# Expert tiles planned in two parts around token tile 20, and token scatters of a routing group issued in two steps

## The chip, the cores and the metric

The kernel runs on one core of a Trainium2 chip. Its time is the device time in microseconds (us). The engines are TensorE (PE, with its weight loads as PEld), VectorE (DVE), ScalarE (ACT), GpSimd (POOL) and SyncE (SP), which issues most DMAs; each works through its own list of instructions in order and waits on semaphores. GpSimd issues the indirect DMAs (scatters whose row addresses come from a tile).

## The reference, cut to what matters

B x S = 64 x 64 = 4096 tokens of width D = 128. Two attention layers follow each other (16 heads of 8), the second inside a mixture-of-experts block with 8 experts, two for each token.

```python
x = x + xattn(layernorm(x), ctx, ctx)              # first attention, with a decay by distance
src = layernorm(x)
tok = _ln(src + self_attention(src), ln1_g, ln1_b) # second attention
probs = softmax(tok @ gate_w.T + gate_b)
topv, topi = top_k(probs, 2); topv = topv / sum(topv)
for e in range(8):
    h = relu(tok @ w1[e].T + b1[e]) @ w2[e].T + b2[e]
    moe_out = moe_out + combine[:, e:e+1] * h      # combine holds topv at topi
out = x + _ln(tok + moe_out, ln2_g, ln2_b)
```

## The kernel before, in words

The tokens are 32 tiles of 128 (NT = 32). `run_attention` is called by every engine for phase 0 (first attention) and phase 1 (second); it runs a step function over k, one token tile entering per step, each engine working on tiles at fixed distances behind or ahead of k. Below, "step k" counts 32 to 63 for the tiles of phase 1 and goes on to drain the pipeline. In phase 1 VectorE takes the max of the scores (L774), subtracts it (L818), makes kx (L781), adds the residual (L734), takes its statistics (L747, L758), and makes the shift (L797) from a reciprocal root that GpSimd computes for two tiles at a time (L530, L532). ScalarE normalises the tile into `x_all` (L443). GpSimd also adds a row to `src_all` (L559). SP copies each normalised tile into its second slot (L319).

Eight steps after a tile's entry its gate logits are there (L809). Routing works on groups of four tiles, q = 0, 4, ... 28: `route_choice` is twelve dependent lines of VectorE (best and second expert), nine small matmuls count the tokens of each expert (L1130 to L1134), `route_rows` adds them to `running`, and `route_slots` gives each token its row in `packed`, a DRAM tensor with one region for each expert. The function `routing` places two lines at each of six places of VectorE's step. Then GpSimd scatters each token tile twice into `packed` (L567, 64 scatters), one tile per step, two scatters each, from step 45 on.

When all 32 tiles are routed, VectorE computes the plan of expert tiles (L849 to L872): how many tiles of 128 rows each expert has, and for each of NM = 71 expert tiles its expert (`expert_of`) and its row in `packed` (`row_of`). Only the last tile of an expert is partly filled, and the rows behind its tokens are blanked with zeros by SP (L332, 8 DMAs). PE meanwhile does 66 turns of `keep_warm` (L985, a product of no use). DVE and GpSimd apply the first norm's gain and bias to `x_all` (L892, L894, L587, L589), and DVE adds the second norm's bias to the block's input, read back by SP (L325, L887). SP waits until all 64 scatters and the blanks have landed (L341 to L343), then loads expert tiles with three in advance (L354).

The expert loop is `expert_step(k)` on every engine: transpose (L1175), three matmuls with split weights (L1184 to L1186), bias on DVE (L913), transpose (L1194), relu (L489), second product (L1209, L1210), bias and sum on DVE (L928, L940) and a scatter of the result rows by GpSimd (L597). A ring of four buffers holds results: at L936 DVE makes the scatter addresses of tile k and waits for the landing of result k-4. The experts' numbers are loaded into registers 24 at a time (`AT_ONCE`), on DVE and PE in the loop at k = 24 and 48.

The combine stage reads the results back in groups of four token tiles, scales them by the router's shares (ACT, L499), adds them (DVE, L967), normalises (statistics L972, L975, root on GpSimd, shift L949, ACT L509) and scales and adds (L955, L957).

## Time and profile before

| what | us |
|---|---|
| runs: median (lowest to highest of 3) | 615.4 (614.79 to 615.75) |
| profiled execution, its own time | 616.17 |
| its span | 614.3 |
| busy in the span: PE, DVE, ACT, POOL | 510.7, 502.7, 389.5, 320.2 |

The page cuts the span into 40 slices of 15.4 us. PE's busy tenths are 8 or 9 through both attentions, 5 and 1 in slices 23 and 24, 9 through the expert loop and 0 at the end. The second attention is from about 190 to 348 us, the gap with routing's end, plan, scatters and warm-up from 348 to 398, the expert loop from 398 to 562, and the combine stage after it. "Idle before <- releaser" in a row says how long the engine stood idle before the group and who ended it; "issue" means that nothing the profile shows was waited for.

### The profile page before, as it was taken

The page shows a single profiled execution, that of the slowest core. Times are in us where ns is not written, and L with a number is a line of the kernel's source. Part 1 is how long each engine was busy: PE and PEld are TensorE (multiplying, and loading weights), DVE is VectorE, ACT ScalarE, POOL GpSimd, SP SyncE. Part 2 cuts the span into 40 slices and gives each one's busy share as a digit, 9 for nine tenths or more (in the row PEclk, how much of TensorE's full clock was granted, in tenths as well). Part 3 has the DMA queues.
Part 4 walks back from the last instruction along what each step waited for, and adds up shares of the span by engine and source line. Part 5 has one row for each costly group of instructions (what it writes and reads, how often), then busy time and mean ns, then how long its engine had stood idle before and what let it go on. Part 6 is the DMA issues. An engine that isn't in the chain of part 4 may idle for free.

```text
span 614.3 us, 18402 instructions
## 1 busy us (share of the span) xinstructions
PE 510.7 (83%) x6168; PEld 427.7 (70%) x6168; DVE 502.7 (82%) x1399; ACT 389.5 (63%) x881; POOL 320.2 (52%) x417
## 2 busy tenths in 40 slices
PE   8999999999868999999999851999999999994000
PEld 7677777777756877777777641979989989993000
DVE  3799889998855888998899757889989998994784
ACT  3789899898725788888888630044444444441982
POOL 3498898988830112355555677724434443443321
PEclk9999999999998999999999965999999999998555
DMA  5602433322220000111111127112212221222542
GB/s 161 182 20 80 110 87 87 89 78 84 84 67 1 2 11 14 32 33 49 38 44 34 53 64 203 48 38 64 64 57 62 62 62 55 64 58 76 173 128 60
DMA packets 54682, 42.68 MB, mean 69 GB/s; under 512 B 7504, under 2 KB 48592, under 8 KB 54592
## 3 DMA queue, kind: packets, MB, share of 16 engines
q1 hardware_dynamic: 49564, 32.31, 19.2%
q0 software_dynamic: 4320, 8.89, 4.6%
q8 instruction: 53, 0.87, 0.6%
q10 hardware_dynamic: 708, 0.30, 0.2%
q14 instruction: 37, 0.30, 0.2%
HBM read 23.22 MB, written 14.07 MB: 61 GB/s over the span
## 4 chain that ended last, share of the span: by engine, by line
PE 45%; POOL 16%; DVE 13%; issue 10%; ACT 9%; DMA 4%; ACTq 1%; SPq 0%; DVEq 0%; POOLq 0%
POOL prob L575 8%; PE ps_s L1018 6%; PE ps_pt L1113 5%; PE ps_pt L1194 5%; ACT prob L428 3%; PE ps_o L1210 3%; PE ps_y L1210 3%; PE ps_s L985 3%; PE ps_s L1184 3%; POOL w_split L550 2%; PE ps_s L1185 2%; DVE prob L818 2%; PE ps_s L1186 2%; PE ps_o L1096 2%; ACT x_all L509 2%
## 5 line engine op out<-in xcount | busy, mean ns | idle before, releaser
L597 POOL DMA_INDIRECT results<-probt,xs_place x71 | 68.2, 961 | 96.8 <-DVE probt L940 90.7
L1113 PE MATMUL ps_pt<-shapes,prob 128*128 128x128 f32 x512 | 79.3, 279 | 9.2 <-ACT prob L428 6.9
L489 ACT ACTIVATE h_hi<-ps_pt 128x512 fp32r<-128x512 f32 x71 | 42.4, 598 | 50.5 <-PE ps_pt L1194 50.5
L567 POOL DMA_INDIRECT packed<-x_all,slot_u x64 | 65.8, 1027 | 16.6 <-issue 15.1
L1096 PE MATMUL ps_o<-vb,probt 128*64 128x18 f32 x2048 | 71.3, 212 | 3.1 <-ACT probt L396 1.9
L428 ACT ACTIVATE prob<-prob 128x1024 f32<-128x1024 f32 x64 | 67.9, 1061 | 8.2 <-POOL prob L575 8.1
L1018 PE MATMUL ps_s<-kx,q_sb 64*64 64x256 f32 x1024 | 70.0, 388 | 2.7 <-DVE prob L818 2.7
L1096 PEld LDWEIGHTS ps_o<-vb,probt 128*64 128x64 f32 x2048 | 65.0, 138 | 9.4 <-ACT probt L396 4.6
L396 ACT ACTIVATE probt<-ps_pt 128x1024 f32<-128x1024 f32 x64 | 65.6, 1025 | 9.0 <-PE ps_pt L1113 7.6
L575 POOL TENSOR_TENSOR prob<-prob,neg_max 128x1024 f32<-128x1024 f32 x32 | 60.9, 1903 | 20.0 <-DVE neg_max L815 20.0
L483 ACT ACTIVATE x_hi<-ps_in,columns 128x128 fp32r<-128x128 f32 x71 | 32.5, 458 | 60.3 <-PE ps_in L1175 60.3
L1113 PEld LDWEIGHTS ps_pt<-shapes,prob 128*128 128x128 f32 x512 | 58.7, 143 | 15.7 <-ACT prob L428 15.3
L530 POOL TENSOR_SCALAR rs_b<-mv_b 128x2 f32<-128x2 f32 x32 | 7.2, 224 | 93.4 <-DVE mv_b L758 93.4
L457 ACT ACTIVATE q_sb<-ps_in,bias_q,shapes 128x128 f32<-128x128 f32 x128 | 51.3, 454 | 6.5 <-PE ps_in L1109 6.5
L781 DVE SCALAR_TENSOR_TENSOR kx<-ps_qk,columns,shapes 128x512 f32<-128x512 f32 x64 | 47.5, 743 | 8.9 <-PE ps_qk L1071 4.8
L918 DVE SCALAR_TENSOR_TENSOR h_lo<-ps_pt,h_hi 128x512 fp32r<-128x512 f32 x71 | 49.0, 690 | 6.5 <-ACT h_hi L489 1.3
L774 DVE TENSOR_REDUCE neg_max<-ps_s 128x16 f32<-128x1024 f32 x32 | 39.2, 1224 | 16.3 <-PE ps_s L1018 16.3
L772 DVE TENSOR_TENSOR prob<-ps_s,decay 128x1024 f32<-128x1024 f32 x32 | 39.2, 1225 | 14.5 <-PE ps_s L1018 14.1
L913 DVE TENSOR_TENSOR probt<-ps_s,b_wide 128x512 f32<-128x512 f32 x71 | 48.3, 680 | 0.3
L1018 PEld LDWEIGHTS ps_s<-kx,q_sb 64*64 64x64 f32 x1024 | 33.8, 132 | 21.0 <-ACT q_sb L457 9.7
L1194 PE MATMUL ps_pt<-shapes,probt 128*128 128x128 f32 x284 | 42.5, 272 | 0.4 <-DVE probt L913 0.4
L1194 PEld LDWEIGHTS ps_pt<-shapes,probt 128*128 128x128 f32 x284 | 35.2, 140 | 10.2 <-DVE probt L913 0.6
(175 smaller groups left out, 1361.6 us busy)
## 6 DMA issues: line engine op xcount, KB each, us to landing
xs<-packed SPq DMA_DIRECT2D x71, 64.5 KB, 1.8
w_given<-in_expert_w SPq DMA_DIRECT2D x32, 128.0 KB, 2.6
ctx_in<-in_ctx SPq DMA_DIRECT2D x32, 64.0 KB, 3.0
b_wide<-in_b SPq DMA_DIRECT2D x32, 64.0 KB, 3.2
scratch<-res SPq DMA_DIRECT2D x32, 64.0 KB, 2.4
x_all<-x_all SPq DMA_DIRECT2D x32, 64.0 KB, 1.8
src_all<-scratch SPq DMA_DIRECT2D x8, 256.0 KB, 6.2
prob<-results SPq DMA_DIRECT2D x8, 256.0 KB, 3.0
```

The costliest lines, as they stand in the source:

```text
L396: nc.scalar.activation(probt[:, p % 2, :, :].rearrange("p h q -> p (h q)"), ps_pt[:, :], ACT.Copy).then_inc(att["pt_ready"], 1)
L428: nc.scalar.activation(a, a, ACT.Exp, scale=1.0 / ROOT).then_inc(att["probs_ready"], 1)
L457: line = nc.scalar.activation(q_sb[:, p % 4, half, :], ps_in[:, P:2 * P], ACT.Identity, bias=bias_q[:, phase, half:half + 1], scale=mask_q ...
L567: nc.gpsimd.indirect_dma_start(out=packed, out_offset=bass.IndirectOffsetOnAxis(ap=slot_u[:, c, q:q + 1], axis=0), in_=x_all[:, q, c, :], ...
L575: nc.gpsimd.tensor_tensor(a, a, neg_max[:, p % 2, :].unsqueeze(2).broadcast_to([P, H, S]), ALU.add).then_inc(att["shifted"], 1)
L597: nc.gpsimd.indirect_dma_start(out=results, out_offset=bass.IndirectOffsetOnAxis(ap=xs_place[:, p % 4, :], axis=0), in_=y_sb[:, p % 4, :], ...
L913: v.tensor_tensor(h_sb[:, p % 2, :], ps_s[:, F * (p % 2):F * (p % 2 + 1)], b1_wide[:, e, :], ALU.add).then_inc(moe["hb_ready"], 1)
L918: v.scalar_tensor_tensor(out=h_lo[:, p % 2, :], in0=ps_pt[:, F * (p % 2):F * (p % 2 + 1)], scalar=0.0, in1=h_hi[:, p % 2, :].bitcast(FP32) ...
L1018: m = nc.tensor.matmul(ps_s[q, 256 * c:256 * c + 256], q_sb[rows_of, p % 4, half, q], kx[rows_of, p % 3, :, q], start=True, stop=True)
L1096: m = nc.tensor.matmul(ps_o[64 * b:64 * b + 64, h * VW:(h + 1) * VW], probt[:, p % 2, h, 64 * b:64 * b + 64], vb[:, p % V_RING, b, h, :, : ...
L1113: m = nc.tensor.transpose(ps_pt[:, h * P:(h + 1) * P], prob[:, p % 2, 2 * h:2 * h + 2, :], ident[:, :])
L1194: m = nc.tensor.transpose(ps_pt[:, F * (p % 2) + c * P:F * (p % 2) + (c + 1) * P], h_sb[:, p % 2, c * P:(c + 1) * P], ident[:, :])
```

## The change

1. The plan is made twice by a function `plan(first, n)`, one line for each n. The first (16 lines, four at the end of VectorE's steps 63 to 66) counts only full tiles of the first T1 = 20 token tiles and gives the first N1 = 32 expert tiles. The second (17 lines) is made in VectorE's expert steps 0 to 16 and gives the other 39, with what the first has taken subtracted.
2. The expert loop starts when the first 20 token tiles are scattered and the first plan is known. SP blanks the region ends just before it loads expert tile 26, and waits for the other token tiles and the blanks before tile 32. Of the 24 scatters of token tiles 20 to 31, GpSimd issues ten before its expert loop and the rest one behind each result's scatter at p = 1 to 18 with p % 4 not 0.
3. In attention the scatters of a group are issued by four in two steps. `routing` places one line at a place, and each of its three sets of six lines spans the end of one step and the start of the next; the counting comes one step later.
4. Gain and bias of the first norm are applied by GpSimd, per tile, in attention, from `x_all` into `src_all`. The combine stage then works in `src_all`, and SP reads the block's input into `x_all` in the expert loop (one DMA each at tiles 40 to 47). VectorE's four additions to it and the shares' lines come after the expert loop.
5. Numbers are loaded by chunks of 8, 24, 24 and 15 at tiles 0, 8, 32 and 56. PE does 3 turns of `keep_warm` in each of steps 64 to 75 and 8 before the experts in place of 66.
6. In the combine stage `scale_and_add` comes two groups late in place of one, ahead of the statistics.

```diff
-AT_ONCE = 24
+CHUNKS = {0: 8, 8: 24, 32: 24, 56: 15}
+T1, N1 = 20, 32
@@ run_attention
-            for n in range(-6, NT + (14 if phase else 6)):
+            for n in range(-6, NT + (15 if phase else 6)):
@@ SP
+            def rows_blank():
+                sp.wait_ge(moe["tiles_known"], 2)
+                last = load_values(mybir.EngineType.SP, ends, 0, N_EXP, N_EXP * REGION, row_range)
+                for e in range(N_EXP):
+                    sp.dma_start(packed[bass.ds(last[e], P), :], zero_tile[:, :]).then_inc(blanked, 16)
             sp.wait_ge(moe["tiles_known"], 1)
             load_rows(0)
-            for n in range(4):
-                sp.wait_ge(packed_out[n], 2 * 16 * NT // 4)
-            sp.wait_ge(blanked, 16 * (1 + N_EXP))
+            for n in range(T1 // 4):
+                sp.wait_ge(packed_out[n], 2 * 16 * 4)
...
-                    if p > 0 and p % AT_ONCE == 0:
+                    if p == N1 - 6:
+                        rows_blank()
+                    if p == N1:
+                        for n in range(T1 // 4, NT // 4):
+                            sp.wait_ge(packed_out[n], 2 * 16 * 4)
+                        sp.wait_ge(blanked, 16 * (1 + N_EXP))
+                    if p > 0 and p in CHUNKS:
                         load_rows(p)
+                    if N1 + 8 <= p < N1 + 16:
+                        n, c = (p - N1 - 8) // 2, p % 2
+                        sp.dma_start(x_all[c * 64:c * 64 + 64, 8 * n:8 * n + 8, 0, 0:D], s_v[c, :, 8 * n:8 * n + 8, :]).then_inc(x1_read[n], 16)
@@ GpSimd, attention
-                q = k - 13 - NT
-                if phase == 1 and 0 <= q < NT:
...
+                p = k - 7
+                if phase == 1 and live(p, phase):
+                    q = p - NT
+                    pool.wait_ge(att["y_ready"], p + 1)
+                    nc.gpsimd.tensor_tensor(src_all[:, q, :], x_all[:, q, 0, 0:D], ln1[:, 0, :], ALU.mult).then_inc(moe["x_gain"], 1)
+                    pool.wait_ge(moe["x_gain"], q + 1)
+                    nc.gpsimd.tensor_tensor(src_all[:, q, :], src_all[:, q, :], ln1[:, 1, :], ALU.add).then_inc(moe["x_beta"], 1)
+                q = k - 14 - NT
+                if phase == 1 and 0 <= q < T1 and q % 4 < 2:
+                    for n in (q + q % 4, q + q % 4 + 1):
+                        for c in range(TOP):
+                            scatter(n, c)
@@ GpSimd, experts
+            later = iter([(q, c) for q in range(T1, NT) for c in range(TOP)])
+            for n in range(10):
+                scatter(*next(later))
...
+                    if p % 4 and 3 * p // 4 < 2 * (NT - T1) - 10:
+                        scatter(*next(later))
@@ VectorE
-            def routing(place, k, phase):
-                late, pair = place // 3, [2 * (place % 3), 2 * (place % 3) + 1]
-                behind = {(3, 1): 11, (0, 0): 12, (1, 0): 13}.get((k % 4, late))
+            def routing(n, k, phase):
+                k -= 1
+                behind = {2: 10, 3: 11, 1: 13}.get(k % 4)
...
+            def plan(first, n):
...
+                if n:
+                    dve.wait_ge(counter, n)
+                if n == 0 and first:
+                    line = v.scalar_tensor_tensor(out=filled[:, :], in0=running[:, :], scalar=float(1 - P), in1=region_at[:, :], op0=ALU.add, op1=ALU.subtract)
...
+                line.then_inc(moe["tiles_known"] if n == (15 if first else 16) else counter, 1)
...
-                routing(0, k, phase)
+                routing(3, k - 1, phase)
...
+                if phase == 1 and 0 <= k - 2 * NT + 1 < 4:
+                    for n in range(4):
+                        plan(True, 4 * (k - 2 * NT + 1) + n)
...
+                if 0 <= k < 17:
+                    plan(False, k)
@@ VectorE, combine
                 if g >= 1:
                     shift(g - 1)
+                if g >= 2:
+                    scale_and_add(g - 2)
...
-                if g >= 1:
-                    scale_and_add(g - 1)
+            scale_and_add(NT // COMBINE - 2)
@@ TensorE
+                if 2 * NT <= k < 2 * NT + 12:
+                    if k == 2 * NT:
+                        pe.wait_ge(att["v_ready"], 4 * NT)
+                    keep_warm(ps_in, 3)
...
-            keep_warm(ps_s, 66)
+            keep_warm(ps_s, 8)
```

## Rows read from the trace of the kernel before

**Rows 1.** Stretch: us, each engine's busy us (instructions), PE clock, DMA share, GB/s.

```profile
385.00:560.00 175.00, 170.46 (x1251) 154.87 (x1250) 157.89 (x432) 74.84 (x142) 77.19 (x74) 1.00 0.20 57
```

**Rows 2.** Chain that ended last, in the gap: start, us, what.

```profile
370.60 0.19 PE ps_qk L1130
...
379.38 2.21 issue
381.59 16.77 PE ps_s L985 x132
```

**Rows 3.** Timeline of POOL at the gap's end: start, us, instruction, [idle before <- releaser].

```profile
389.35 0.96 POOL L567 DMA_INDIRECT packed<-x_all,slot_u  x1 [0.30 <-issue]
391.81 3.23 POOL L587 TENSOR_TENSOR x_all<-x_all,rows 128x1024 f32<-128x1024 f32 x1 [1.50 <-DMA packed<-x_all,slot_u]
```

**Rows 4.** Timeline of DVE, second attention, L774 alone.

```profile
289.43 1.22 DVE L774 TENSOR_REDUCE neg_max<-ps_s 128x16 f32<-128x1024 f32 x1
...
299.01 1.23 DVE L774 TENSOR_REDUCE neg_max<-ps_s 128x16 f32<-128x1024 f32 x1 [0.66 <-PE ps_s L1018]
...
304.01 1.23 DVE L774 TENSOR_REDUCE neg_max<-ps_s 128x16 f32<-128x1024 f32 x1 [0.66 <-PE ps_s L1018]
...
310.20 1.22 DVE L774 TENSOR_REDUCE neg_max<-ps_s 128x16 f32<-128x1024 f32 x1
```

**Rows 5.** Groups by line on POOL, 268 to 348: busy us, mean ns | idle.

```profile
L567 POOL DMA_INDIRECT packed<-x_all,slot_u x31 | 30.8, 995 | 7.4 <-issue 7.4
L559 POOL TENSOR_TENSOR src_all<-src_all,row_add 128x128 f32<-128x128 f32 x15 | 6.9, 457 | 0.2
L532 POOL TENSOR_TENSOR rs_b<-rs_b,neg_half 128x2 f32<-128x2 f32 x8 | 5.8, 723 | 0.7
```

**Rows 6.** Stretches for the granted clock (the column behind POOL's).

```profile
358.00:360.00 2.00, 1.14 (x5) 0.90 (x5) 0.83 (x4) 0.87 (x3) 1.70 (x2) 0.51 0.20 66
384.00:386.00 2.00, 2.00 (x14) 2.00 (x13) 2.00 (x3) 0.00 (x0) 1.70 (x2) 0.66 0.39 105
```

**Rows 7.** Line L1175 (min/median/max ns, first to last start), then PE's timeline.

```profile
L1175 PE MATMUL ps_in<-shapes,xs x71: 270/272/332, 398.2 to 552.5; 128*128 128x128 f32 x71
...
447.18 0.27 PE L1175 MATMUL ps_in<-shapes,xs 128*128 128x128 f32 x1
...
449.35 0.27 PE L1175 MATMUL ps_in<-shapes,xs 128*128 128x128 f32 x1
...
452.34 0.30 PE L1175 MATMUL ps_in<-shapes,xs 128*128 128x128 f32 x1 [0.68 <-issue]
```

**Rows 8.** Tile results: its scatters and landings; timelines of POOL and DVE.

```profile
L597 POOL DMA_INDIRECT results<-probt,xs_place x71: 957/960/1008, 406.6 to 562.2; - x71
...
DMA to landing us min/median/max: 2.6/3.4/5.5
...
461.79 0.96 POOL L597 DMA_INDIRECT results<-probt,xs_place  x1 [1.86 <-DVE probt L940]
...
464.54 0.15 DVE L936 TENSOR_TENSOR xs_place<-xs,shapes 128x1 uint32<-128x1 f32 x1
...
562.17 0.96 POOL L597 DMA_INDIRECT results<-probt,xs_place  x1 [0.52 <-issue]
```

**Rows 9.** SP's queue, timeline; then a DMA issue row: KB each, us to landing.

```profile
380.46 5.15 SPq L332 DMA_DIRECT2D packed<-zero_tile  x8
...
xs<-packed SPq DMA_DIRECT2D x71, 64.5 KB, 1.8
```

**Rows 10.** Timeline of DVE: the moved additions, and combine.

```profile
382.44 4.63 DVE L887 TENSOR_TENSOR src_all<-src_all,rows 128x1024 f32<-128x1024 f32 x4 [2.25 <-issue]
...
569.68 0.69 DVE L967 TENSOR_TENSOR x_all<-x_all,prob 128x512 f32<-128x512 f32 x1 [8.30 <-ACT prob L499]
...
586.31 0.69 DVE L955 TENSOR_TENSOR x_all<-x_all,rows 128x512 f32<-128x512 f32 x1 [0.60 <-ACT x_all L509]
...
590.92 0.69 DVE L955 TENSOR_TENSOR x_all<-x_all,rows 128x512 f32<-128x512 f32 x1 [0.60 <-ACT x_all L509]
```

More of the change, by code:

```diff
@@ L190, in build @@
         expert_w_in = [sem(f"expert_w_in{n}") for n in range(4)]
-        packed_out = [sem(f"packed_out{n}") for n in range(NT // 8)]
+        packed_out = [sem(f"packed_out{n}") for n in range(NT // 4)]
         xs_in = [sem(f"xs_in{n}") for n in range(4)]
@@ L235, in load_experts @@
             if 0 <= k < NM:
[L236 removed]
+                values = load_values(engine, expert_of, k, CHUNKS[k], N_EXP - 1,
                                      "experts' numbers are counts of at most N_EXP - 1 terms that are 0 or 1")
```

217 lines of the change are left out of this document (119 added, 98 removed).

## The prediction

> **What bounds the kernel now.** I read four views in order. The stretches come first: attention fills TensorE to about 350 us, and the experts fill it again from 400 to 555, where it works 170.46 of 175 us [rows 1]; between them it has 1.14 of 2 us and less [rows 6]. The chain of waits says what stands there. The last group's counting matmuls run at 370.60; then VectorE makes the plan of expert tiles, 16.77 us of warm-up matmuls follow from 381.59, and the first expert tile's transpose comes after them at 398.2 [rows 2, 7]. GpSimd's rows tell that the warm-up only fills a wait: its token scatters follow each other at 1.26 us (0.96 busy, 0.30 between), the last begins at 389.35, and all have landed at 391.81, where L587 can start [rows 3]. So the limit of this gap is GpSimd's queue (24 scatters, 30 us, for tiles 20 to 31 alone), and beneath it a chain that ends at 370.6. The third view is one engine's list in attention: the max of the scores (L774) starts every 5.00 us in plain steps, yet four steps with a group's routing take 310.20 - 289.43 = 20.77 [rows 4]. The fourth is the expert loop: one tile per 2.17 us, PE full, DVE at 157.89 of 175 us, both close to the limit [rows 1, 7]. I compare everything with the profiled execution: 616.17 us around a span of 614.3, and 0.8 above the median 615.4.
>
> **Attention, routing spread.** Before, 12 dependent lines stand together in one step and 8 in the next. After, at most one line stands at a place, six in three steps of four. Plain steps leave DVE about 0.66 us idle before L774; [rows 4] show it at both. A single line between independent work costs about 0.1 us, six of them 0.6, so they fit, and a group should take 4 x 5.00 = 20.0 plus 0.2 for the counting matmuls. The saving is 0.55 us x 5 groups = 2.7 us. Bounds: 0 (the lines still delay DVE) and 3.7 (all 0.75 of each).
>
> **Attention, GpSimd.** Added are x_gain and x_beta (two 128x128 operations per tile; nearest row L559, 0.457 us). A group of four steps then holds 8 scatters of 1.26 = 10.1, two rstd pairs of about 1.0 (L532's 0.72 and its small partner) = 2.1, and 12 operations of 0.46 plus gaps = 7 at most [rows 3, 5]: 18.7 of 20.2 us. It fits, but it is nearly full. Four bunched scatters take 5.1 us and stand between a pair's variance and its rstd, 6.1 us in all; DVE asks for the rstd one step (5.00), its idle 0.66, L774's 1.2 and the kx line later, over 6.8 us after [rows 4]. I take 0; the other bound is 5 groups x 1 us = 5, which no reason excludes.
>
> **The gap.** The first 20 token tiles' scatters end while attention ends, so SP waits for them no longer. The first plan's 16 lines (20 tiles, 32 rows, so shorter than the 71 of L862) stand in the last four steps' shadow. Eight of them, 0.2 to 0.4 us each, may push the last residual by 2 us; against that the rstd of the last pair no longer waits behind a scatter (1.26), and warm PE steps save about 0.5. I take 0 for the end of the chain, bounds -1 and +2. What is late next is PE's own order: counting of the last group at 370.6 - 2.7 = 367.9 (to 368.3 with its nine matmuls), three keep_warm bursts of 3 turns, 8 expert numbers (L332's SP loads 8 in 1.1 us, PE 24 in 2.21 [rows 2], so 0.8), and 8 turns. A turn is two matmuls of 0.107 us at the full clock: 132 of them took 16.77, of which 3.8 at half (the clock row 384:386 averages 0.66, so it rose at 385.4) [rows 2, 6]. That is 17 x 0.213 = 3.6 us. The first transpose starts at 368.3 + 0.8 + 3.6 = 372.7. The clock was granted 0.51 from 358 on, though, and rose only in the stretch 384 to 386 [rows 6], after 3.8 us of dense matmuls. After the change bursts fill the steps from 64 on, but PE still waits 3 us for the last routing. I take a loss of 0.8 (half of the turns half cold), so 373.5; bounds 372.7 and 377. SP is earlier: tile 31 is normalised some 4.6 us ahead of that count (its logits and 12 choice lines of 0.22 stand between), so its copy goes by 363.3, then 8 values and four loads follow. DVE has its slots 1.3 after the count and its numbers 0.9 later: 370.5. From 398.2 to 373.5 is **-24.7 us**, the 2.7 of attention within it.
>
> The Trainium skill (TensorE: Matmul & The Clock Gate, "What's actually happening") says the array's default is the throttled state and activity releases it. The trace agrees, with 3.8 us of half clock at the head of the old warm-up; by that rule the shorter warm-up would hand the first expert steps a half clock.
>
> **Expert loop.** It takes 552.5 - 398.2 = 154.3 us, 2.17 a tile plus start and two register loads (a load of 24 makes 2.99 of 2.17; with the restart after it some 1.5) [rows 7]. Four things are added.
> (a) 24 token scatters: 10 run before the first result (364 to 376.6; the first result's scatter comes at 373.5 + 8.4 = 381.9, since 8.4 lie between 398.2 and 406.6, so they are hidden) [rows 7, 8]; 14 stand behind results of tiles 1 to 18. Now a result's scatter needs 0.96 busy and 0.52 of issue when queued [rows 8]; with a token scatter 1.48 + 1.26 = 2.74 against 2.17. Three of four steps gain 0.57 of lag. The ring has little slack: the scatter begun at 461.79 is asked for by L936 at 464.54, 2.75 later, and a landing takes 2.6 at the least, 3.4 in the median [rows 8]. So lag of more than 0.4 stops DVE, then PE: 14 x 0.57 = 8.0, less 0.4 recovered in each of four plain steps and 0.5 at the end, 5.9; I take 5.5. Bounds: 3 (issue only 0.3) and, were each landing put behind another, 24 (below).
> (b) SP blanks the region ends before it loads tile 26: 8 values 1.1 and 8 issues 5.15 [rows 9] = 6.2 us, where it had 2.17. With 0.7 around it and 1.8 to land, tile 26 comes 8.7 after place_ready of tile 21 [rows 9]; PE wants it some 2.7 steps after that, 5.8 us. A stall of **3 us**, not hidden, since the loads run only three ahead. Bounds 1 and 4.
> (c) Register loads at 8, 32 and 56 in place of 24 and 48: one of 15 values more, +0.9, less 0.5 that the first shares with (a): +0.4.
> (d) The second plan's 17 lines, one per DVE step (5 us of work by the like lines of the old plan, against (175 - 157.9)/80 = 0.2 idle a step [rows 1]): in steps that (a) stretches to 2.45 they cost 0 to 1; I take 0.3.
> Sum **+9.3**.
>
> **Combine.** L887's four additions, 4.63 us [rows 10], move here, with the shares' three lines (0.9). DVE stands idle 8.30 us before the first L967 [rows 10]; 5.5 fits, cost 0; without that cover it would be 5.5. x_gain/x_beta are gone from DVE. Now the scale of group g-2 comes ahead of the statistics: a period was 590.92 - 586.31 = 4.61 with 0.60 of wait for ScalarE [rows 10]. It becomes DVE's own 4.0 to 4.1. Six periods x 0.53 and 0.8 at the end: **-4.0** (bounds -2 and -5). ScalarE's norms and shares fill nearly as much, so no more can come.
>
> **The sum.** -24.7 + 9.3 - 4.0 = -19.4: 616.2 - 19.4 = 596.8 by the profiled execution, 596.0 on the scale of the median.
>
> **Rivals.**
> (1) *Token scatters hide.* If landing has more slack than 0.4 us, or the issue gap of a result shrinks while a token scatter runs, (a) costs 0 to 2 and the time is 591. For it: GpSimd has 0.96 of work in 2.17 us, and the row at 461.79 shows it waiting 1.86 [rows 8]. Against: two kinds of scatter still need 2.74 in a row.
> (2) *Cold or crowded.* The clock is low when the experts begin (+3.5: the 17 turns and first tiles at half), or GpSimd, at 18.7 of 20.2, holds the rstd back in five groups (up to +5). Time 600 to 604. For it: the granted 0.51 [rows 6]; against: 36 turns added in the tail. The Trainium skill's rule above sides with this one. The +3.5 is 17 x 0.213 at half, from [rows 2, 6].
> (3) *The result ring turns into latency.* Each result lands behind a token's scatter: issue 0.52, 1.26 of the scatter ahead, 3.4 to land, 1.3 of its neighbour's landing and 0.3 of DVE are 6.8 for two steps, 3.4 a step instead of 2.17, 24 us over 19 tiles in place of 5.5, which with the cold start of (2) gives 596 + 18.5 + 3.5 = 618. It decides against the change from about 3.4 us a step with that start. Against: back-to-back scatters at 1.26 landed within 1.5 us of the last one's end [rows 3].
> (4) *It doesn't do what it says:* experts still start after a late scatter, since SP's order or DVE's plan is late. SP waits for five groups that are done by 356, so at most 2 us.
>
> **How the numbers follow.** Forecast 596.0: chance 0.50 for 593 to 599. Rival 1, 591: 0.22. Rival 2, 602: 0.23. Rival 3, 618: 0.03; rival 4 and the rest, 598 to 610: 0.02. The range leaves out rival 3 and the ends of 1 and 2: 588 to 604. A measurement tells about 0.2% (1.2 us) from no change; all cases but rival 3 are faster by more: faster 0.96, same 0.01, slower 0.03.
>
> **What would show it.** First L1175 near 373.5; L774 at 5.0 us also in routing groups; a pitch of about 2.45 us in tiles 1 to 19, with DVE waiting at L936's line for results; one TensorE pause of 3 us at tile 26; 4.1 us per combine group; no GpSimd wait on VectorE in bunched steps. It is wrong if the last chain of routing slips by more than 2 us, if the pitch is 2.17 from the start, or if the clock is 0.5 into the first expert tiles.

## The result and the profile after

The changed kernel takes 604.2 us (median of 4 runs, 603.8 to 606.15), the kernel before 615.1 beside it (4 runs, 612.8 to 615.75): ratio 0.984, 95% interval 0.980 to 0.987. The forecast was 596.0 with 588 to 604, so the direction was right and the forecast gain some 8 us too large. The profiled execution is 604.37 us around a span of 602.6, to be set against 616.17 and 614.3. The 11.7 us between the spans divide as follows; each border is the start of one row.

| stretch, and the rows that bound it | before | after | change | forecast |
|---|---|---|---|---|
| start to first expert transpose (L1175, now L1246) | 398.2 | 375.3 | -22.9 | -24.7 |
| expert loop, first to last transpose | 154.3 | 162.6 | +8.3 | +9.3 |
| last transpose to first addition of combine (L967, now L1031) | 17.2 | 17.4 | +0.3 | 0 |
| first addition to last scale line (L955, now L1018) | 38.3 | 39.8 | +1.5 | -4.0 |
| last scale line to the end of the span | 6.4 | 7.5 | +1.2 | 0 |

Most of the difference to the forecast is the combine stage (5.5 us), and the first two rows, which look nearly right, hold errors of both signs. The loop is also the least steady row: in six other traces with the changed kernel's expert loop it took 162.0 to 167.7 us. The line L1246 of the changed kernel answers to [rows 7]:

```profile
L1246 PE MATMUL ps_in<-shapes,xs x71: 270/273/415, 375.3 to 537.9; 128*128 128x128 f32 x71
its engine sat idle before it (us, times) until:
  issue: 9.1, 14
  DMA xs<-packed: 5.6, 4
  DVE x_lo L949: 2.7, 5
```

**End of attention.** Routing spread over the steps did what was forecast: from the first max of the scores (L774, now L863) to the last it is 151.7 us in place of 153.9. The last one starts at 342.78 (before 344.78). But the last residual is at 360.41 where it was at 359.09, 17.63 us after that max instead of 14.31. The chain of waits of the changed kernel, 347 to 371, says why:

```profile
347.23 0.96 POOL packed L541
...
348.54 0.73 POOL rs_b L555
...
349.30 0.42 DVE rs_b L886
...
351.11 0.43 DVE past L765
...
351.87 0.28 DVE res L823
...
354.82 0.96 POOL packed L541
355.80 0.47 POOL src_all L582
...
357.43 0.73 POOL rs_b L555
...
358.19 0.42 DVE rs_b L886
...
360.41 0.29 DVE res L823
...
361.63 1.48 PE ps_in L1050 x6
...
363.55 1.48 PE ps_in L1050 x6
...
371.09 0.18 PE ps_qk L1195
```

Four token scatters in a row (L541), then the root (L555) that VectorE waits for, then lines of the first plan (L765) ahead of the residual (L823), the same once more, and from 361 on warm-up bursts at half clock between the last products. So all three kinds of filler that the change put here (token scatters, the first plan, and bursts, each of three turns or six matmuls) stand in the chain. The last group's counting (L1130, now L1195) is at 371.09, later than the 370.60 of [rows 2], where 368.3 was expected.

**Expert loop.** The pitch is 2.17 from the start. GpSimd's timeline shows two kinds of scatter taking turns in the same 0.30 us gap:

```profile
387.59 1.01 POOL L541 DMA_INDIRECT packed<-x_all,slot_u  x1 [0.30 <-DVE xs_place L981]
388.90 0.96 POOL L622 DMA_INDIRECT results<-probt,xs_place  x1 [0.30 <-issue]
390.17 0.96 POOL L541 DMA_INDIRECT packed<-x_all,slot_u  x1 [0.31 <-issue]
```

So a result with a token scatter takes 2.53 us (0.96 + 0.30 + 0.96 + 0.31), not 2.74. Tiles 9 to 20 lose 3.0 us in all against 2.17 each, about 1.1 of it a register load. Then come the blanks. SP's queue, and TensorE's list of L1246:

```profile
425.60 2.25 SPq L368 DMA_DIRECT2D xs<-packed  x2
428.63 4.25 SPq L343 DMA_DIRECT2D packed<-zero_tile  x8
433.11 7.39 SPq L368 DMA_DIRECT2D xs<-packed  x4
```

```profile
430.96 0.30 PE L1246 MATMUL ps_in<-shapes,xs 128*128 128x128 f32 x1 [0.26 <-DVE x_lo L949]
435.78 0.33 PE L1246 MATMUL ps_in<-shapes,xs 128*128 128x128 f32 x1 [2.19 <-DMA xs<-packed]
439.25 0.41 PE L1246 MATMUL ps_in<-shapes,xs 128*128 128x128 f32 x1
```

The four pitches around tile 26 are 2.58, 4.82, 3.47 and 2.66, together 4.85 above 4 x 2.17. One more loss had no term in the forecast: while the block's input is read (256 KB per DMA), VectorE waits for landings of results, and the seven pitches of tiles 40 to 46 add up to 17.8 in place of 15.2. VectorE's rows at the addresses line (L936, now L981):

```profile
475.94 0.16 DVE L981 TENSOR_TENSOR xs_place<-xs,shapes 128x1 uint32<-128x1 f32 x1 [0.43 <-DMA results<-probt,xs_place]
478.78 0.16 DVE L981 TENSOR_TENSOR xs_place<-xs,shapes 128x1 uint32<-128x1 f32 x1 [0.83 <-DMA results<-probt,xs_place]
...
483.71 0.16 DVE L981 TENSOR_TENSOR xs_place<-xs,shapes 128x1 uint32<-128x1 f32 x1 [0.82 <-DMA results<-probt,xs_place]
```

**Combine.** One period is 4.86 us (before 4.61, [rows 10]; forecast 4.1). VectorE, then GpSimd, in one period:

```profile
576.33 1.45 DVE L1031 TENSOR_TENSOR src_all<-src_all,prob 128x512 f32<-128x512 f32 x2
578.71 0.17 DVE L1012 SCALAR_TENSOR_TENSOR rs_z<-mv_z,rs_z 128x4 f32<-128x4 f32 x1 [0.93 <-POOL rs_z L638]
578.79 0.68 DVE L1018 TENSOR_TENSOR src_all<-src_all,rows 128x512 f32<-128x512 f32 x1
```

```profile
576.50 0.58 POOL L636 TENSOR_SCALAR rs_z<-mv_z 128x4 f32<-128x4 f32 x1 [2.67 <-DVE mv_z L1041]
577.16 1.52 POOL L638 TENSOR_TENSOR rs_z<-rs_z,neg_half 128x4 f32<-128x4 f32 x1
```

Before, the same two lines of GpSimd were 0.23 and 1.04:

```profile
590.40 0.23 POOL L609 TENSOR_SCALAR rs_z<-mv_z 128x4 f32<-128x4 f32 x1 [3.25 <-DVE mv_z L975]
590.72 1.04 POOL L611 TENSOR_TENSOR rs_z<-rs_z,neg_half 128x4 f32<-128x4 f32 x1
```

Against [rows 10], ScalarE's wait of 0.60 went, and one of 0.93 for GpSimd came in its place. The statistics are now the last thing that VectorE does in a period, and the root must fit under the two additions alone; running beside them it takes 2.18 us instead of 1.36. L636 ends at 577.08, when the first addition (0.7 of the 1.45) is over, and L638 0.9 after the second. The Trainium skill (SBUF — State Buffer, "🔬 SBUF: two separate sides") says that VectorE and GpSimd share one port pair as an exclusive lock, which a VectorE operation with two SBUF inputs takes too, against a GpSimd operation that reads SBUF, and that the other one fully blocks. These rows agree with it: each of the two GpSimd lines ends only after an addition beside it has ended.

### The profile page after: what moved, and what is told of

Read it like the earlier page. It is cut to its first block, busy times and chain, and to the rows that moved or that the text cites. A ratio compares the mean times of both kernels' runs of the same rounds, so it can differ in the third digit from the quotient of the medians.

```text
span 602.6 us, 18387 instructions
## 1 busy us (share of the span) xinstructions
PE 507.7 (84%) x6124; PEld 422.5 (70%) x6124; DVE 491.7 (82%) x1408; ACT 388.9 (65%) x881; POOL 344.5 (57%) x479
## 4 chain that ended last, share of the span: by engine, by line
PE 44%; POOL 19%; ACT 10%; issue 8%; DMA 8%; DVE 7%; SPq 2%; ACTq 1%; POOLq 0%; DVEq 0%
POOL prob L603 7%; PE ps_s L1083 6%; PE ps_pt L1178 6%; ACT prob L442 4%; PE ps_pt L1265 4%; DMA results<-probt,xs_place 3%; PE ps_s L1255 2%; PE ps_o L1281 2%; PE ps_y L1281 2%; POOL w_split L573 2%; PE ps_s L1256 2%; PE ps_s L1257 2%; PE ps_o L1161 2%; PE ps_o L1280 2%; PE ps_y L1280 2%
## 5 line engine op out<-in xcount | busy, mean ns | idle before, releaser
L541 POOL DMA_INDIRECT packed<-x_all,slot_u x64 | 62.9, 983 | 34.7 <-issue 14.1
L1178 PEld LDWEIGHTS ps_pt<-shapes,prob 128*128 128x128 f32 x512 | 58.0, 141 | 15.7 <-ACT prob L442 15.1
L494 ACT ACTIVATE x_hi<-ps_in,columns 128x128 fp32r<-128x128 f32 x71 | 32.5, 457 | 48.8 <-PE ps_in L1246 48.8
L863 DVE TENSOR_REDUCE neg_max<-ps_s 128x16 f32<-128x1024 f32 x32 | 39.2, 1225 | 15.5 <-PE ps_s L1083 15.3
L861 DVE TENSOR_TENSOR prob<-ps_s,decay 128x1024 f32<-128x1024 f32 x32 | 39.2, 1225 | 14.7 <-PE ps_s L1083 14.3
L907 DVE TENSOR_TENSOR prob<-ps_s,neg_max 128x1024 f32<-128x1024 f32 x32 | 38.5, 1202 | 0.0
```

What stands on the lines that cost most here:

```text
L541: nc.gpsimd.indirect_dma_start(out=packed, out_offset=bass.IndirectOffsetOnAxis(ap=slot_u[:, c, q:q + 1], axis=0), in_=x_all[:, q, c, :], ...
L1178: m = nc.tensor.transpose(ps_pt[:, h * P:(h + 1) * P], prob[:, p % 2, 2 * h:2 * h + 2, :], ident[:, :])
```

## The experiments

In each, "first transpose" and "loop" are read as in the table above; medians stand against the kernel before on the same chip. The kernel before, measured anew each time, had medians from 615.1 to 617.4, so kernels are compared by their ratios to it. One trace is one execution: its absolute times differ by up to 4 us at the last max and its loop by up to 6 between kernels alike up to there, while the times after the last max repeat within 1 us; smaller moves there mean nothing.

### The order of the combine stage

`order_before`: the scale of the group before, behind the statistics, as in the kernel before. `order_late`: two groups late, but behind the statistics. The edit of `order_late`:

```diff
-                if g >= 2:
-                    scale_and_add(g - 2)
                 dve.wait_ge(moe["z_ready"], TOP * (g + 1))
...
+                if g >= 2:
+                    scale_and_add(g - 2)
```

> The changed kernel with one part undone: scale_and_add(g-1) behind the statistics, as before. Theory (GpSimd's two lines for the reciprocal root, 0.58 + 1.52 us in the changed kernel against 0.23 + 1.04 before, are stretched because they now run beside VectorE's L1031 additions, which read two SBUF operands, and VectorE then waits 0.93 for them): they fall back to 0.23 + 1.04 and the period of a combine group goes from 4.86 to 4.60 us; the kernel gets 1 to 2 us shorter, about 603. Rival (the new source and target tiles of the combine stage, src_all in place of x_all, cost the time): the period stays above 4.8 and GpSimd's lines stay at 2.1 us.

> The changed kernel with scale_and_add(g-2) behind the statistics of group g in place of ahead of them, so that GpSimd's root for group g has 1.33 us of scale_and_add and 1.45 us of the next additions beside it, 2.8 in all. Theory (the period of 4.86 is aggregate, then GpSimd's 2.2 us, then shift, with only 1.45 us of cover): the wait of 0.93 goes, the period becomes 4.0 to 4.1 us, as the prediction had it, and the kernel gets 4 to 5 us shorter, near 600. Rival (GpSimd is stretched further by the additional two-operand lines, each conflict adding its own 0.5 us): its two lines grow to 2.8 us or more and the period is 4.5 or more.

`order_before`: 605.9 us (6 runs), ratio 0.981 [0.979, 0.983], period 4.60 to 4.61, and GpSimd's two lines are back at their old lengths:

```profile
585.55 0.23 POOL L636 TENSOR_SCALAR rs_z<-mv_z 128x4 f32<-128x4 f32 x1 [3.25 <-DVE mv_z L1039]
585.87 1.04 POOL L638 TENSOR_TENSOR rs_z<-rs_z,neg_half 128x4 f32<-128x4 f32 x1
```

So the new source and target tiles cost nothing, and the order alone does. `order_late`: 600.3 us (598.9 to 601.5, 4 runs), ratio 0.974 [0.972, 0.976], period 3.88 to 3.89, first addition to last scale 33.85 us. Its VectorE over one period:

```profile
575.04 1.48 DVE L1031 TENSOR_TENSOR src_all<-src_all,prob 128x512 f32<-128x512 f32 x2
576.44 0.16 DVE L1012 SCALAR_TENSOR_TENSOR rs_z<-mv_z,rs_z 128x4 f32<-128x4 f32 x1
576.56 0.87 DVE L1036 BATCH_NORM_STATS2 stats_z<-src_all 128x6 f32<-128x128 f32 x4
577.35 0.36 DVE L1039 BATCH_NORM_AGGREGATE mv_z<-stats_z 128x2 f32<-128x6 f32 x4
577.63 0.66 DVE L1018 TENSOR_TENSOR src_all<-src_all,rows 128x512 f32<-128x512 f32 x1
578.32 0.69 DVE L1020 TENSOR_TENSOR src_all<-src_all,x_all 128x512 f32<-128x512 f32 x1
```

There is no wait left. Being two groups late is worth what was forecast for it, and more (4.61 to 3.88, and 4.4 us from the first addition to the last scale against the kernel before); the new place ahead of the statistics took all of it away. GpSimd's root is still stretched here (0.58 and 1.45), but it has 2.8 us of other work above it in place of 1.5.

### Routing alone, on the kernel before

The places of `routing` as in the change, with counting and scatters one step later, everything else as before.

```diff
-                behind = {(3, 1): 11, (0, 0): 12, (1, 0): 13}.get((k % 4, late))
+                k -= 1
+                behind = {2: 10, 3: 11, 1: 13}.get(k % 4)
...
-                routing(0, k, phase)
+                routing(3, k - 1, phase)
...
-                routing(3, k, phase)
+                routing(0, k, phase)
```

> The kernel before with one part of the change alone: the routing lines one at a place, counting one step later, each tile's scatters one step later and two in a step as before. No plan in two parts. Theory (the spread saves 0.55 us a group in attention, but the time is set by GpSimd's queue of scatters, which starts one step later): L774 of step 63 comes near 342.8 in place of 344.8, yet the last scatter stays near 389 to 391, so the kernel is within 1 us of before. Rival (the attention gain reaches the end): 2 us shorter, 613.2.

613.0 us (611.4 to 613.8, 4 runs), ratio 0.994 [0.991, 0.996]. Last max at 343.73 (before 344.78), last residual at 356.02, counting at 368.53, first transpose at 396.19. I had expected nothing at the end, since GpSimd's scatters bind; the last of them even began 2.4 us later than [rows 3], at 391.80, and the experts still started 2.0 us sooner. They follow the plan and the 66 turns behind it, not the landed scatters. SP's first expert load, which waits for all scatters and blanks, shows the distance; the kernel before first, then this one:

```profile
391.93 10.11 SPq L354 DMA_DIRECT2D xs<-packed  x5
```

```profile
394.44 5.64 SPq L354 DMA_DIRECT2D xs<-packed  x5
```

A load lands 1.8 us after its issue (median). So in the kernel before the first tile was there near 393.7 and TensorE, busy with its warm-up, began at 398.2; here both are ready near 396.2. The bottleneck that the prediction named for the gap was wrong by this: TensorE's chain of plan and warm-up ended last, by some 4 us. What a shorter warm-up alone would give the kernel before was not run.

### What holds the end of attention

Five kernels took the fillers away one by one.

`unbunched`: two scatters in each of four steps.

```diff
-                if phase == 1 and 0 <= q < T1 and q % 4 < 2:
-                    for n in (q + q % 4, q + q % 4 + 1):
-                        for c in range(TOP):
-                            scatter(n, c)
+                if phase == 1 and 0 <= q < T1:
+                    for c in range(TOP):
+                        scatter(q, c)
```

> The changed kernel with the scatters of the first 20 token tiles spread as before, one tile (two scatters) in each step, in place of four in each of two steps. Theory (the chain at the end of attention slips because four bunched scatters of the last group stand ahead of the root and of the row addition: VectorE waits 1.03, 0.63 and 1.05 us for GpSimd in steps 64, 66 and 66): these waits go, the last residual (L823) comes 2 to 2.7 us earlier than 360.4, and the first expert transpose 1 to 2.5 us earlier than 375.3. Rival (the chain is held by TensorE's warm-up bursts at the low clock, or by VectorE's plan lines): first transpose within 0.5 us of 375.3.

`no_gain`: in both GpSimd lines of gain and bias, `src_all[:, q, :]` becomes `src_all[:, q, 0:1]`, and their inputs likewise; gain and bias of the other 127 columns are left out.

> The changed kernel whose two GpSimd operations per tile for the first norm's gain and bias in attention work on one column instead of 128 (the rest of the gain and bias is left out, so the block's output lacks it). Theory (GpSimd is too full in the last routing groups): the two cost about 0.2 each in place of 0.45, some 2 us less in each group of four steps, so the root, the residual's row and the token scatters come sooner; the last residual moves from 360.41 to 357.5 to 358.5, and the first expert transpose from 375.3 to about 373. Rival (the bursts of warm-up matmuls between the attention's own, at half clock, hold the end of attention): the last residual stays within 0.7 us of 360.4 and the first transpose within 1.

`late_bursts`:

```diff
-                    keep_warm(ps_in, 3)
+                    if k >= 2 * NT + 5:
+                        keep_warm(ps_in, 3)
```

> The changed kernel without the bursts of warm-up matmuls in its steps 64 to 68; those from step 69 on stay. Theory (three of these bursts stand on TensorE's path between the last residual's products, at up to 1.48 us each at half clock): the last residual goes from 360.4 to about 358.5, the last group's counting from 371.1 to 368.5 to 369.5, and the first expert transpose from 375.3 to 373 or 374. Rival (the roots and VectorE's own lines hold this chain, and the bursts fill idle time): the counting stays within 0.7 us of 371.1; and with less work ahead the clock rises later, so the first transpose comes at 375.5 to 377.

`late_plan`: `unbunched`, and

```diff
-                if phase == 1 and 0 <= k - 2 * NT + 1 < 4:
+                if phase == 1 and k == 2 * NT - 1:
+                    plan(True, 0)
+                if phase == 1 and 0 <= k - 2 * NT - 3 < 4:
```

> The changed kernel with its token scatters unbunched (two in each of four steps) and 15 of the first plan's 16 lines moved from VectorE's steps 63 to 66 to steps 67 to 70; only the line that reads the counts stays at 63. Theory (from the last max to the last residual the changed kernel takes 17.63 us: 1.3 of it GpSimd's bunch, about 4 the plan's lines on VectorE, 12.3 the rest): 12.3 to 13.5 us, the last group's counting 3 to 4 us sooner than 371.1 and the first transpose at about 371.5 to 372.5. Rival (the bursts on TensorE take over the chain once VectorE is free, or the moved lines now delay the last routing): 15 us or more for the stretch, or the counting later than 370; first transpose at 374 or more.

`no_warm`:

```diff
-                if 2 * NT <= k < 2 * NT + 12:
+                if 2 * NT <= k < 2 * NT + 9:
...
-            keep_warm(ps_s, 8)
```

> The changed kernel without the last three warm-up bursts of attention (steps 73 to 75) and without the eight turns ahead of the experts: 34 of the warm-up matmuls gone, 4.0 us of TensorE's queue. Theory (the start of the experts is set by TensorE's own warm-up, 371.43 to 375.2, while VectorE is ready near 373.6): the first transpose comes near 373.7, 1.6 us earlier, with the clock still at full: 1 to 2 us shorter. Rival (the clock falls to 0.5 and the first tiles run at half): first transpose as early, but the first expert tiles take 2 to 4 us more, and the kernel is 0 to 3 us longer.

Times after the last max, in us, and the median with its ratio:

| kernel | last residual | last counting | first transpose | median, ratio |
|---|---|---|---|---|
| before | 14.3 | 25.8 | 53.4 | |
| routing alone | 12.3 | 24.8 | 52.5 | 613.0, 0.994 |
| after | 17.6 | 28.3 | 32.5 | 604.2, 0.984 |
| unbunched | 16.4 | 28.8 | 32.9 | 604.4, 0.982 |
| no_gain | 17.6 | 28.4 | 32.6 | 606.4, 0.982 |
| late_bursts | 17.6 | 29.8 | 34.0 | 610.0, 0.987 |
| late_plan | 14.2 | 29.9 | 34.0 | 606.9, 0.985 |
| no_warm | 17.6 | 28.5 | 30.8 | 608.1, 0.986 |

Against routing alone, the fillers together cost 5.3 us at the last residual and 3.5 at the last counting. `unbunched` brings 1.3 of the 5.3 back and the late plan 2.2 more; gain, bias and the bursts of steps 64 to 68 none. But nothing reaches the counting, and the ratios of all five overlap that of the changed kernel. Taking the early bursts out even made the counting later, by 1.5 us (four traces with the end of attention unchanged had 28.9 to 29.3). The granted clock (in each row the third number from the end) shows a likely reason: without them it stayed at 0.50 until 372, where the changed kernel had 0.84 and 1.00 from 364 on. `late_bursts`:

```profile
364.00:368.00 4.00, 2.45 (x19) 2.31 (x19) 2.65 (x14) 1.79 (x4) 2.93 (x7) 0.50 0.11 33
368.00:372.00 4.00, 4.00 (x21) 4.00 (x20) 1.95 (x14) 0.46 (x1) 3.00 (x3) 0.50 0.44 104
```

In `late_plan` the chain passes through two scatters at 358.25, gain and bias, the root at 361.99, then the plan's lines at their new place, and one burst at 366.69: each piece taken out of the chain let another stand in it, and TensorE, whose granted clock was 0.50 from 360 to 372, ran the bursts that were left at half speed. So the theory of one culprit fell each time. What is shown is the sum, and that no part taken out by itself gives the counting back; the fillers' shares in its 3.5 us, and the 1.9 left of the 5.3, stay open. The four bursts of steps 69 to 72 were never taken out.

`no_warm` is the other side. Its windows:

```profile
368.00:372.00 4.00, 1.84 (x21) 1.59 (x20) 2.83 (x15) 0.00 (x0) 3.08 (x4) 1.00 0.47 114
372.00:376.00 4.00, 1.40 (x4) 1.07 (x5) 1.07 (x7) 0.92 (x2) 3.08 (x4) 0.50 0.16 54
376.00:380.00 4.00, 4.00 (x17) 2.99 (x17) 2.48 (x7) 1.36 (x3) 2.97 (x4) 0.65 0.22 66
```

The experts start 1.7 us sooner after the last max, on a clock of 0.50, and their first four pitches take 8.1 us instead of 6.8. So the cold start costs 1.3 us and the missing warm-up gives 1.7: about even. The rest of its loop, 167.1 instead of 162.6, lies in later waits (3.79 at tile 14, 5.42 and 3.94 at the blanks), such as other traces with the same loop show too, and its ratio overlaps that of the changed kernel. The changed kernel's 2.1 + 1.9 us of warm-up thus kept the clock at 1.00 from 368 on, all through the first expert tiles, and the cold start of rival 2 did not occur; that they shorten the kernel is not shown.

### The expert loop

`blanks_spread` puts one blank behind the load of each of the tiles 21 to 28; `reads_spread` reads the block's input in 32 pieces of 64 KB at tiles 36 to 67.

```diff
-                    if p == N1 - 6:
-                        rows_blank()
+                    if N1 - 11 <= p < N1 - 3:
+                        rows_blank(p - N1 + 11)
```

```diff
-                    if N1 + 8 <= p < N1 + 16:
+                    if N1 + 4 <= p < N1 + 36:
...
-                        sp.dma_start(x_all[c * 64:c * 64 + 64, 8 * n:8 * n + 8, 0, 0:D], s_v[c, :, 8 * n:8 * n + 8, :]).then_inc(x1_read[n], 16)
+                        sp.dma_start(x_all[c * 64:c * 64 + 64, a:a + 2, 0, 0:D], s_v[c, :, a:a + 2, :]).then_inc(x1_read[n], 16)
```

> The changed kernel with SP's eight blanking DMAs issued one ahead of each of the expert tiles 21 to 28 in place of all ahead of tile 26. Theory (the pause at tiles 25 to 28, 13.5 us for four pitches of 2.17, is SP's queue: tile 26's load waits behind 8 values and 8 issues): the pause goes, pitches stay at 2.17 to 2.4, and the kernel gets 4 to 5 us shorter, near 599.5. Rival (the blanks' transfers themselves hold up the loads of tiles): the same delay appears in smaller parts over tiles 21 to 28, and the time stays within 1.5 us.

> The changed kernel with the block's input read back in 32 DMAs of 64 KB, one at each of the tiles 36 to 67, in place of 8 of 256 KB at tiles 40 to 47. Theory (the long pitches of tiles 40 to 46, 2.33 to 3.01 us, come from 256 KB reads that delay the landing of a result, for which VectorE waits at L981 up to 0.83 us): the pitches return to 2.17 to 2.2 and 2 to 3 us are saved. Rival (each read costs SP or the queues its own time, whatever its size): the loss is spread over 32 tiles and the time stays, or grows by up to 2 us.

`blanks_spread`: 604.7 us, ratio 0.979 [0.975, 0.983]; the pitches 25 to 28 are all 2.17. `reads_spread`: 605.0 us, ratio 0.979 [0.975, 0.984]; the pitches 40 to 46 are 2.17 again. So both causes are right, and yet the medians hardly moved; by the ratio each kernel is some 2.6 us better than the changed one (0.984), but the intervals overlap. In both traces tiles 19 and 20 were slow (3.79 and 3.58 in the one, 3.78 and 3.71 in the other). That is not the price of the repair: in `order_before`, whose loop is that of the changed kernel, the same two take 3.93 and 3.97. One row of `reads_spread`:

```profile
420.06 0.16 DVE L982 TENSOR_TENSOR xs_place<-xs,shapes 128x1 uint32<-128x1 f32 x1 [2.13 <-DMA results<-probt,xs_place]
```

The scatter that it waits for began at 415.65, 4.4 us before. Three kernels asked what makes such landings late: `double` puts two late token scatters behind a result, `tokens_alternate` 13 ahead of the loop and one behind every second result, `line_more` adds one small VectorE line beside each line of the second plan. In this order:

```diff
-                        scatter(*next(later))
+                        for _ in range(2):
+                            for q, c in [t for t in [next(later, None)] if t]:
+                                scatter(q, c)
```

```diff
-            for n in range(10):
+            for n in range(13):
...
-                    if p % 4 and 3 * p // 4 < 2 * (NT - T1) - 10:
+                    if p % 2 and p // 2 < 2 * (NT - T1) - 13:
```

```diff
                     plan(False, k)
+                    v.tensor_scalar(more[:, k, :], steps128[:, 0:N_EXP], 2.0, None, ALU.mult)
```

> The changed kernel with two token scatters, in place of one, behind each result with p % 4 not 0, so that all 14 are issued behind tiles 1 to 9. It measures the price of a token scatter beside the experts. Theory now (a queued scatter follows the one before it at 1.26 us, not 1.48, so one token scatter in three steps of four makes 8.85 us of GpSimd work in 8.68 and is hidden): two of them make 3 x 3.79 + 1.26 = 12.6 in 8.68, so tiles 1 to 10 lose 3.9 us per four steps beyond what the ring takes up, 5 to 8 us in all, with the steps 11 to 19 at 2.17: kernel 4 to 8 us longer. Rival (token scatters do not hold results at all, the ring of four has slack): within 1 us of 604.

> The changed kernel with 13 of the 24 late token scatters ahead of the expert loop (GpSimd stood idle for 4.03 us before the first result, three more of 1.26 fit) and the other 11 behind every second result (p = 1, 3 ... 21) in place of three of four. Theory (GpSimd's queue eats the ring's slack): three scatters in two steps need 3.78 us of 4.34, so the queue never grows and a result's scatter begins as early as before the change. The waits of VectorE for landings at tiles 9 to 20 go (they cost about 2.5 us in the changed kernel's trace), pitch 2.17 but for the register load; experts' loop 162.65 to about 160, median 2 to 3 us lower. Rival (two kinds of scatter slow each other's landing, whatever the queue): landings of 4.4 us stay behind every token scatter, the waits stay or spread to more tiles, loop 162 to 164, median the same within 1 us.

> The changed kernel with one more VectorE line (128x8, about 0.17 us) beside each line of the second plan in expert steps 0 to 16. Theory (VectorE is the bound in these steps: after each wait for a landing the pitch is 2.37, its own work with the plan's line in it, and what a wait takes isn't caught up): a step costs its 0.1 to 0.17 more in all 12 to 17 steps from the first full ones on, tiles 0 to 20 take 1.5 to 2.5 us longer. Rival (the plan's lines hide and only the landings stop the loop): tiles 0 to 20 take the same within 0.7 us.

`double`: 609.7 us (6 runs), ratio 0.987 [0.984, 0.991], loop 169.5. The queue does stop VectorE once it is long: the first 14 pitches take 35.2 us, in the other traces that have token scatters in the loop and a warm start 30.0 to 31.8. `tokens_alternate`: 606.7 us, ratio 0.984 [0.980, 0.987], loop 162.9; waits of 1.09 and 1.49 us at tiles 10 and 16 for results that had been issued 4.1 us before. The rival holds in so far: with the queue shortened the landings are as late. What makes them late stays open; most traces have such a wait at tile 10, 16 or both (TensorE, some three tiles ahead, feels it at tiles 13 and 19). `line_more`: 607.2 us, ratio 0.984 [0.977, 0.991]; tiles 1 to 20 lose no more than in the changed kernel (2.9 us over 2.17 against 3.0). The second plan's lines hide, as forecast.

### All together

`together` has `order_late`, `blanks_spread`, `reads_spread`, `tokens_alternate`, and the additions of the block's input wait for the landing of tile 69's result. `seven_together` adds `unbunched` and the late first plan; `together_late_bursts` has the five with fewer bursts.

```diff
+            dve.wait_ge(y_out[(NM - 2) % 4], 16 * len(range((NM - 2) % 4, NM, 4)))
             for n in range(4):
```

> The changed kernel with five repairs: scale and addition of two groups before behind the statistics; one blank between two expert loads at tiles 21 to 28; the block's input read in 32 pieces of 64 KB; late token scatters 13 ahead and 11 behind every second result; and the additions of the block's input waiting for the landing of the result before the last. Theory (the four losses are separate and add up): combine -4, TensorE's pause at tile 26 -4.5, landings beside the reads -2, queue -2, last result -1; some of it lies in the same ring slack, so -11 in all: first transpose at 375, loop about 155 to 156, median 592 to 595. Rival (the ring's slack is one and the same resource, what one repair gives another wait takes): loop 159 or more and 598 to 600, little better than the late scale alone.

> The kernel of five repairs together (593.0 us) without the bursts in steps 64 to 68. Theory (bursts in the path): first transpose 1.5 to 2 us earlier than its 375.3, nothing else changed, median 591 to 592. Rival (the bursts keep the clock): first transpose at 375 to 377 and first tiles at half clock, median 593 to 595.

> The kernel of five repairs with the unbunched scatters and the late first plan as well. Theory: it keeps what the five gave and starts the experts 3 to 4 us sooner, median 589 to 590.5. Rival (an earlier start meets a lower clock, or late token scatters reach into more results): 591.5 to 594, no better than the five.

| kernel | median (runs) | ratio | first transpose | loop |
|---|---|---|---|---|
| together | 593.0 (6) | 0.961 [0.958, 0.964] | 375.3 | 158.3 |
| together_late_bursts | 592.2 (4) | 0.960 [0.953, 0.967] | 377.5 | 156.6 |
| seven_together | 589.8 (6) | 0.958 [0.955, 0.962] | 379.1 | 154.4 |

The losses are separate and add up in the main: the span of `together` is 591.0 us, where that of the changed kernel was 602.6. Of these 11.6 the combine stage gives 5.9, as `order_late` did alone, and the loop 4.4, where the pitches at blanks and reads had lost 7.5; long pitches of tiles 13 and 19 (3.17 and 3.49, VectorE waiting for landings) hold the rest. The last result's scatter shows the smallest. It ran beside the additions (L1007) in the changed kernel, and ahead of them in `together`; GpSimd's rows, changed kernel first:

```profile
547.12 2.01 POOL L622 DMA_INDIRECT results<-probt,xs_place  x1 [0.55 <-issue]
```

```profile
542.74 0.95 POOL L625 DMA_INDIRECT results<-probt,xs_place  x1 [0.56 <-issue]
```

From the last transpose to the first addition of combine it is 16.4 us then, not 17.4. `together_late_bursts` has the median that its theory named, but not for its reason: its experts start 33.8 us after the last max, 1.4 later than in `together`, as in `late_bursts`; the median is within the noise of that of `together`. `seven_together` starts its experts no sooner (379.1, with a last max at 345.1: 34.0 us between, as in `late_plan`), so its theory fell; but its loop has none of the landing waits at tiles 10 to 20 and takes the 154.4 us of the kernel before, with blanks, reads and 11 token scatters inside. Why those waits are missing there and not in `together`, I can't say; they differ between traces of like kernels. The interval of its ratio overlaps that of `together`. Both are well under the two given kernels.

## Why the prediction was partly right

- **Spread routing, -2.7:** -2.2 from the first max to the last, in every trace with the change; one step of a group still takes 5.29 us. Held.
- **GpSimd in attention, taken as 0 with 5 as its bound:** nothing in the steady groups. The count of 18.7 of 20.2 us was an upper bound (15.1 busy of 20.3 in the trace) and sufficed for full groups, but it did not look at the last steps, where the pipeline drains and four scatters meet shorter steps; there the order of the queue costs 1.3.
- **"I take 0 for the end of the chain, bounds -1 and +2":** the failed step at the start. The last counting came 3.5 us later than with routing alone, 2.8 later than its forecast 368.3. The plan's lines were weighed (2 us) against savings that did not come: the root still stands behind scatters (347.23, 354.82), and TensorE's clock was 0.50 from 360 to 364. The chain runs through scatters, plan lines and bursts in turn; the shares stay open, as said above, but taking out the early bursts gained nothing.
- **Numbers, turns and clock, 0.8 + 3.6 + 0.8:** 34 matmuls took 2.11 + 1.87 = 4.0 us, and neither the load of the numbers nor a low clock shows behind the count. 371.1 + 4.2 gives the 375.3; these terms were 1.0 too large and hid part of the step above.
- **The bottleneck of the gap:** named wrongly (GpSimd's queue, where TensorE's warm-up ended last), harmless for the sum, since what is late next was costed from TensorE's own order.
- **(a) Token scatters, 5.5, with (d), 0.3:** mis-sized; about 2 in the trace of the changed kernel, 2 to 6 in six with the same loop. The 0.52 us gap of a result's scatter was taken from a row where it was not queued but began 0.8 after the VectorE line that it waits for; queued the gap is 0.30, so each of three steps lags by 0.36 instead of 0.57, and a plain step, at 1.26 of 2.17, takes back 0.9. The mechanism, a ring with little slack, stands: `double` brought it out. Rival 1 was right here for the changed kernel's own trace. One row was also misread: the landing line of [rows 8], taken as the time of a scatter, belongs to SP's 16 reads of `results` in the combine stage (L366), as the view of that line alone shows:

```profile
L366 SPq DMA_DIRECT2D prob<-results x8: 320/418/616, 564.5 to 580.7; - x8
...
DMA to landing us min/median/max: 2.6/3.4/5.5
```

  For the scatters themselves only VectorE's requests tell: in the kernel before, 63 of 67 results had landed when they were asked for, 3.14 us after the scatter's start in the median, and the other four made VectorE wait until 3.4 to 3.6. So no run shows the 2.6 and 3.4 as times of a scatter; how large the slack is, taken as 0.4, and the price of rival 3, which builds on the 3.4, stay open.
- **(b) Blanks, 3, bounds 1 and 4:** the four pitches lose 4.85. The pause itself was as counted, but the loads behind it are late too, three in a row.
- **(c) Register loads, 0.4:** the three loads of numbers take 3.3 us over 2.17 a tile, the two before took 2.8. Held.
- **Missing term:** the reads of 256 KB, 2.6 us.
- **Combine, -4.0, bounds -2 and -5:** the step that failed most, +1.5. It read ScalarE's wait as the only one and never asked whether GpSimd's root fits the cover that the new order leaves it: two additions of 0.7, against 1.36 us of root that grows to 2.18 beside them. `order_late` shows the forecast's price at 3.88 per period, -4.4 in all, for the other order; that "no more can come" than 4.1 because of ScalarE was wrong too.

Beyond these terms, the last 1.2 us at the end of the span had none. They are in every trace with the change (7.0 to 7.5 us from the last scale to the end) and not without it (6.4), and they lie behind the issue of the last output copies; the cause stays open.

## What to carry to other kernels

When a step is moved in one engine's order, follow every engine that answers it, and give each its time beside the work that now runs with it, not the time that it had alone. Filler placed in a draining pipeline (prefetches, plans, warm-up) is in the chain as soon as the steps get shorter than the filler; taking out one piece gives nothing where another stands in line behind it. A burst of transfers between loads that run three ahead is better dealt out one by one: in both kernels that did so the pitches there went back to 2.17. And before a row is used as the price of one instruction, see which instructions its view counts.

## What the runs showed of the hardware

- Two small GpSimd operations took 0.23 and 1.04 us beside statistics and per-row scaling, 0.58 and 1.52 beside VectorE additions of two SBUF operands; an indirect scatter's issue took 2.01 instead of 0.96 beside such additions of 128x1024.
- Queued indirect scatters of either kind follow each other at 1.26 us; one that is not queued starts 0.8 after the end of the VectorE line that it waits for. In nine kernels with token scatters in the loop, a 64 KB result that VectorE waited for at tile 10 or 16 landed 3.9 to 4.6 us after its scatter's start (3.4 to 3.6 in the four waits of the kernel before).
- The clock, 0.50 from 360 to 364, averaged 0.84 from 364 to 368, after two bursts of three turns between the last products (361.5 and 363.4), and was 1.00 from 368 on into the expert tiles. In `late_bursts`, without the bursts of steps 64 to 68, it stayed at 0.50 until 372; in the kernel before, with the same products and no bursts, from 360 until the long warm-up.
